# Graph network kernel: two of TensorE's semaphores raised by a drain instead of by the last matmul

## The chip, the cores and the metric

The kernel runs on one core of one Trainium2 chip. The metric is the device time of one execution in microseconds (us). Engines are named as in the profile: PE is TensorE (PEld its weight loads), DVE VectorE, ACT ScalarE, POOL GpSimd, SP SyncE.

## The reference

Four graph layers on one graph of 3,125 nodes (64 features each) and 100,000 edges sorted by their target, each behind a layer norm and added to a residual. The change touches only the first of the four, which is itself three transformer convolutions one after the other:

```
q = x @ Wq + bq;  k = x @ Wk + bk;  v = x @ Wv + bv;  e = edge_attr @ We
alpha = sum(q[dst] * (k[src] + e)) / sqrt(64)            # one number an edge
p = exp(alpha - segment_max(alpha, dst)[dst]);  w = p / segment_sum(p, dst)[dst]
agg = segment_sum((v[src] + e) * w, dst)
x = agg + x @ Ws + bs        # then relu, and a layer norm after the first two
```

The other three (ten steps of propagation, an edge convolution, and one attention layer) come after it and aren't touched.

## The kernel before

`conv(l)` computes one convolution. The edges are put into slots of 128 edges that all have their targets in one block of 128 nodes. Two slots are a batch (`BT = 2`); there are 415 batches (`NBAT`). The node rows of a slot are gathered by the source index with an indirect DMA that GpSimd issues (L569, one for each slot, so 830 in a convolution), the edge attributes come by SyncE's queue (L593), both into a ring of 57 batches (`RING`).

For each batch j there are two kinds of work, done by loops written out in Python:

- Scores. ScalarE makes a one-hot matrix from the batch's target rows (`one_hot_rows`, L617 and L620, semaphore `oht`). TensorE **expands** with it (`expand`, L684): 2 float32 matmuls spread the per-node factors `U` over the edges; each is executed as two passes, so a batch has four weight loads and four matmul records. Semaphore `pu` tells that the result is in PSUM. VectorE multiplies it with the gathered row (`product`, L793, semaphore `pr`), and ScalarE sums (L628, `ra`).
- Sums. When the weights of a window are known, VectorE builds weighted one-hot matrices (`weighted`, L813, in the third convolution L816 too; semaphore `woh`), TensorE **aggregates** (`aggregate`, L695: four passes again; in the third convolution four more at L699 for the 32 other edge attributes), and semaphore `bmm` tells that the sum is in PSUM. VectorE adds it to its block (`add`, L826).

The softmax needs a maximum over all edges of a node, so batches are handled in windows (`WIN_BATCHES`: eight of 45, then 30, 15 and 10). In step k of window w the scores of a batch of w and the sums of a batch of w-1 are worked on side by side; then comes the window's softmax, a serial exchange between VectorE, TensorE and ScalarE (L734 to L745). After the last window follow ten batches of sums alone. In the first two convolutions TensorE also counts sources (`count_sources`, L707: two small bfloat16 matmuls a batch, for the first 196 batches of each).

TensorE's order is that of the code: in each step `expand(j + 1)`, then the `aggregate` of a batch 45 earlier, then `count_sources(j)`. At every fifth `expand` it loads five block numbers from memory into registers (`row_values`, L86, TENSOR_LOAD). `expand(j)` waits for `oht` of j and for `pr` of j-2; `aggregate(j)` for `woh` of j and `add` of j-2. The two PSUM buffers of each kind alternate. Waiting for `pu`: VectorE's `product`, and ScalarE before it writes over a one-hot matrix (three buffers). Waiting for `bmm`: VectorE's `add` and `weighted`, and, 57 batches on, GpSimd's and SyncE's loads into the ring (`slot_free`).

Of the kernel before, what the change touches and what calls it, by code (L numbers as in the profile page):

```python
# [108 lines left out]
def build(nc, a, out):  # L109
# [8 lines left out]
    with ctx:  # L118
# [375 lines left out]
        def conv(l):  # L494
# [51 lines left out]
            def window_of(j):  # L546
                return next(w for w in range(NWIN) if j < sum(WIN_BATCHES[:w + 1]))
# [4 lines left out]
            with phase(nc, names) as (block, s):  # L552
# [108 lines left out]
                def _(pe):  # L661
                    for i in range(5):
                        if i:
                            pe.wait_ge(s["hc"], i)
                        for c in range(5):
                            ins = pe.transpose(ps[0:D + 1, 3072 + c * P:3072 + (c + 1) * P], H[:, 5 * i + c, 0:D + 1], identf[:, :])
# [4 lines left out]
                        for c in range(5):  # L671
                            o = 1536 * (i % 2) + 512 * (c // 2) + UW * (c % 2)
                            ins = pe.matmul(ps[:, o:o + UW], HT[i % 2][0:D + 1, c * P:(c + 1) * P], WU[l][0:D + 1, :],
                                            start=True, stop=True)
# [3 lines left out]
                    def expand(j, b):  # L678

                        pe.wait_ge(s["oht"], j + 1)  # L680
                        if j >= 2:
                            pe.wait_ge(s["pr"], j - 1)
                        for q in range(BT):
                            ins = pe.matmul(UPS[j % 2][:, q * AB:(q + 1) * AB], OHT[j % 3][:, q * P:(q + 1) * P],  # L684
                                            U[:, bass.ds(b, 1), :].rearrange("p a b -> p (a b)"), start=True, stop=True)
                        ins.then_inc(s["pu"], 1)

                    def aggregate(j):

                        pe.wait_ge(s["woh"], j + 1)  # L690
                        if j >= 2:
                            pe.wait_ge(s["add"], j - 1 + window_of(j - 2))
                        r = (BT * j) % R_SLOTS
                        for q in range(BT):
                            ins = pe.matmul(BPS[j % 2][:, 0:AB], WOH[j % 2][:, q], RING[:, r + q, D32:D32 + AB],  # L695
                                            start=q == 0, stop=q == BT - 1)
                        if last:
                            for q in range(BT):
                                ins = pe.matmul(BPS[j % 2][:, AB:CW], WOD[j % 2][:, q], RING[:, r + q, 0:D32],  # L699
                                                start=q == 0, stop=q == BT - 1)  # L700
                        ins.then_inc(s["bmm"], 1)

                    def count_sources(j):

# [8 lines left out]
                    def block_of(j):  # L713
# [3 lines left out]
                        return regs[0][j % REGS]  # L717

                    expand(0, block_of(0))
                    for w in range(NWIN + 1):  # L720
                        for ja, jb in steps(w):
                            for j in ja:
                                if j + 1 < NBAT:
                                    expand(j + 1, block_of(j + 1))
                            for j in jb:
                                aggregate(j)
                            for j in ja:
                                if hist and j < HIST:
                                    count_sources(j)
                        if w == NWIN:  # L730
                            break
                        n = WIN_N[w]
                        pe.wait_ge(s["ra"], sum(WIN_BATCHES[:w + 1]))
                        pe.transpose(LPS[0:n, :], AL[w % 2][:, 0:n], identf[:, :]).then_inc(s["turned"], 1)  # L734
                        pe.wait_ge(s["scanned"], w + 1)
                        pe.matmul(RPS[:, 0, 0:n], FW[0:n, P - 1:P], identf[0:n, 0:n], start=True, stop=True)
                        pe.matmul(RPS[:, 1, 0:n], MX[0:n, 0:1], identf[0:n, 0:n], start=True, stop=True).then_inc(s["ends"], 1)
                        pe.wait_ge(s["chained"], w + 1)
                        if w:
                            pe.matmul(EPS_, ONES[0:1, :], DL[:, 0:1], start=True, stop=True)  # L740
                        for q in range(2):
                            ins = pe.matmul(CPS[0:n, q:q + 1], FG[q][:, 0:n], identf[0:1, 0:1], start=True, stop=True)
                        ins.then_inc(s["spread"], 1)
                        pe.wait_ge(s["expd"], w + 1)
                        pe.transpose(TPS[:, 0:n], EX[0:n, :], identf[0:n, 0:n]).then_inc(s["pturned"], 1)  # L745
# [12 lines left out]
                    for i in range(5):  # L758
# [5 lines left out]
                        for c in range(5):  # L764
                            o = 2048 + 512 * (i % 2) + c * D
                            ins = pe.matmul(ps[:, o:o + D], AT[i % 2][:, c * P:(c + 1) * P], WVE[:, l], start=True, stop=True)
# [717 lines left out]
```

## Time and profile before

| | |
|---|---|
| median of 3 runs | 5499.32 us (5495.85 to 5506.85) |
| the profiled execution | 5511.02 us, its span 5509.2 us |
| three convolutions | about 103 to 3489 us of the span |
| PE, PEld busy | 69%, 58% of the span |
| DVE, ACT, POOL busy | 59%, 52%, 55% |
| mean granted TensorE clock | 0.758 of full speed |

All times in the trace count from the start of the span. [...]

### The profile page before, as it was taken

Reading aid. Unit: us, or ns where it says so; the run is one execution under the profiler, and the core shown is the slowest. Engines: PE = TensorE matmul, PEld = TensorE weight load, DVE = VectorE, ACT = ScalarE, POOL = GpSimd, SP = SyncE. Lnnn points to the kernel's source line nnn. Section 1 sums busy time; section 2 is a strip of 40 time slices with the busy share of each in tenths; the row PEclk is TensorE's granted clock in tenths of the full one; section 3 lists DMA queues with packets and bytes.
Section 4 is the critical chain, followed back from the end, with each engine's and each line's share of the span. In section 5 each row is a group of like instructions: output and inputs, shape, how many; then the busy total and the mean of one; then the engine's idle time right before and its main releaser. Section 6 shows DMA issues by size and latency. Waiting matters only on the chain. (4 is left out here: it accounts for less than half of the span.)

```text
span 5509.2 us, 94199 instructions
## 1 busy us (share of the span) xinstructions
PE 3785.8 (69%) x24422; PEld 3222.4 (58%) x24422; DVE 3261.4 (59%) x10010; ACT 2852.2 (52%) x9731; POOL 3008.4 (55%) x3366
## 2 busy tenths in 40 slices
PE   3666666656666666667878778466667999776465
PEld 2556555545555555557777777322225999765465
DVE  6566555565665555627766777666665333425775
ACT  0755566536655566356666554388884000005685
POOL 4777777747777777477777774488884000000000
PEclk8677777875777777758777787699998999865555
DMA  2444444424444444244444442000000000000001
GB/s 59 105 93 94 87 97 94 90 50 99 91 91 93 93 94 94 44 96 95 94 94 94 88 94 54 12 1 1 1 1 1 2 2 2 13 13 1 2 1 20
DMA packets 504578, 309.83 MB, mean 56 GB/s; under 512 B 430833, under 2 KB 431523, under 8 KB 504073
## 3 DMA queue, kind: packets, MB, share of 16 engines
q1 hardware_dynamic: 422921, 217.19, 15.6%
q0 software_dynamic: 81152, 86.78, 9.5%
q8 instruction: 211, 3.46, 0.3%
q14 instruction: 294, 2.41, 0.1%
HBM read 296.88 MB, written 6.82 MB: 55 GB/s over the span
## 5 line engine op out<-in xcount | busy, mean ns | idle before, releaser
L569 POOL DMA_INDIRECT arena<-node_table,arena x2490 | 2379.5, 956 | 869.3 <-issue 658.0
L684 PE MATMUL ps<-arena 128*128 x4980 | 1142.2, 367 | 445.4 <-DVE arena L793 336.9
L628 ACT ACTIVATE arena<-arena 128x129 f32<-128x129 f32 x2490 | 748.5, 301 | 985.5 <-DVE arena L793 975.3
L684 PEld LDWEIGHTS ps<-arena 128*128 128x128 f32 x4980 | 892.4, 253 | 540.6 <-issue 526.0
L695 PE MATMUL ps<-arena 128*128 128x129 f32 x4980 | 1037.0, 344 | 157.5 <-DVE arena L813 91.9
L793 DVE TENSOR_TENSOR arena<-ps,arena 128x258 f32<-128x258 f32 x1245 | 527.2, 423 | 859.0 <-DMA arena<-node_table,arena 767.0
L695 PEld LDWEIGHTS ps<-arena 128*128 128x128 f32 x4980 | 868.4, 246 | 236.9 <-DVE arena L813 133.2
L813 DVE TENSOR_SCALAR arena<-arena 128x128 f32<-128x128 uint16 x2490 | 889.5, 363 | 86.7 <-PE ps L699 32.7
L1078 PE MATMUL ps<-arena 128*128 128x192 bf16 x6875 | 590.7, 248 | 56.2 <-PEq L81 40.2
L1008 POOL TENSOR_SCALAR al<-arena 128x128 bf16<-128x128 uint16 x792 | 545.0, 698 | 147.3 <-PE ps L1034 113.9
L1078 PEld LDWEIGHTS ps<-arena 128*128 128x128 bf16 x6875 | 588.2, 98 | 58.5 <-issue 54.8
L617 ACT ACTIVATE arena<-arena 128x256 f32<-128x256 bf16 x1245 | 615.5, 494 | 0.0
L1017 DVE TENSOR_SCALAR arena<-arena 128x400 bf16<-128x400 uint16 x1584 | 440.4, 334 | 222.9 <-PE ps L1031 222.1
L1031 PE MATMUL ps<-arena,al 128*128 128x400 bf16 x1584 | 367.2, 357 | 281.8 <-POOL al L1008 174.3
L620 ACT ACTIVATE arena<-arena 128x256 f32<-128x256 f32 x1245 | 520.5, 418 | 39.6
L826 DVE TENSOR_TENSOR arena<-arena,ps 128x129 f32 (+1 forms) x1245 | 365.7, 294 | 176.0 <-issue 95.0
L628 ACT ACTIVATION_READ_ACCUMULATOR arena<-arena 128x1 f32 x2490 | 464.2, 186 | 0.0
L1031 PEld LDWEIGHTS ps<-arena,al 128*128 128x128 bf16 x1584 | 136.9, 102 | 503.1 <-POOL al L1008 335.7
L208 ACT ACTIVATE arena<-arena 128x25 f32<-128x25 f32 x4 | 0.9, 223 | 614.9 <-DVE arena L201 614.9
L816 DVE TENSOR_SCALAR arena<-arena 128x128 f32<-128x128 uint16 x830 | 300.4, 362 | 0.0
L1375 PE MATMUL ps<-arena 128*128 128x65 f32 x1250 | 268.0, 418 | 41.4 <-DVE arena L1419 41.4
L1375 PEld LDWEIGHTS ps<-arena 128*128 128x128 f32 x1250 | 267.0, 333 | 42.9 <-DVE arena L1419 42.9
(298 smaller groups left out, 3944.9 us busy)
## 6 DMA issues: line engine op xcount, KB each, us to landing
arena<-in_attr SPq DMA_DIRECT2D x1245, 96.0 KB, 3.5
arena<-slot_rows SPq DMA_DIRECT2D x249, 320.0 KB, 3.9
arena<-node_table,arena POOLq DMA_INDIRECT x2490
residual<-arena SPq DMA_DIRECT2D x3, 800.0 KB, 5.2
arena<-residual SPq DMA_DIRECT2D x3, 800.0 KB, 5.9
node_table<-arena SPq DMA_DIRECT2D x10, 165.0 KB, 2.9
arena<-in_x SPq DMA_DIRECT2D x2, 800.0 KB, 7.3
node_table<-arena SPq DMA_DIRECT2D x1, 825.0 KB
```

The costliest lines, as they stand in the source:

```text
L569: pool.indirect_dma_start(out=RING[:, t % R_SLOTS, XO:RW], out_offset=None, in_=xt_t[:, :], in_offset=bass.IndirectOffsetOnAxis(ap=IDX[:, ...
L617: act.activation(o, ROWB[r % 2][:, (j % 5) * BT * P:(j % 5 + 1) * BT * P], ACT.Square, bias=pid1, scale=-1.0)\
L620: act.activation(o, o, ACT.Relu, bias=1.0, scale=-1.0).then_inc(s["oht"], 1)
L628: ins = act.activation(PR[j % 3][:, q], PR[j % 3][:, q], ACT.Copy, accum_out=AL[w % 2][:, c:c + 1])
L684: ins = pe.matmul(UPS[j % 2][:, q * AB:(q + 1) * AB], OHT[j % 3][:, q * P:(q + 1) * P], U[:, bass.ds(b, 1), :].rearrange("p a b -> p (a b) ...
L695: ins = pe.matmul(BPS[j % 2][:, 0:AB], WOH[j % 2][:, q], RING[:, r + q, D32:D32 + AB], start=q == 0, stop=q == BT - 1)
L793: dve.tensor_tensor(PR[j % 3], UPS[j % 2].rearrange("p (a b) -> p a b", b=AB), RING[:, r:r + BT, D32:D32 + AB], ALU.mult).then_inc(s["pr"], 1)
L813: ins = dve.tensor_scalar(WOH[j % 2][:, q], iota1[:, 0:P], DZT[:, t:t + 1], PT[w % 2][:, c:c + 1], ALU.is_equal, ALU.mult)
L1008: ins = pool.tensor_scalar(OHL[t % 3][:, j], iota1[:, 0:P], LOF[:, t, j:j + 1], None, ALU.is_equal)
L1031: pe.matmul(WPS[t % 4], OHL[t % 3][:, j], OHK[(G4 * t + j) % 8], start=j == 0, stop=False).then_inc(s["used"], 1)
L1078: last = pe.matmul(ps[:, o + 256 * c:o + 256 * c + 3 * D], adj3[:, sx, bass.ds((d0 + c) * P, P)], g3[:, sx].rearrange("p a b -> p (a b)"), ...
L1375: last = pe.matmul(EO[:, c * (D + 1):(c + 1) * (D + 1)], XB[sx % 2][:, c * P:(c + 1) * P], Z[:, sx], start=sx == 0 and c == 0, stop=sx == ...
```

## The change

In `expand` and in `aggregate` the semaphore increment is taken off the last matmul and put on a drain instruction of TensorE that stands directly behind it. The increments, their number and all waits stay as they are, and no other instruction moves: each engine's other rows stand in the same order as before. There are two drains for each batch, 415 batches and three convolutions: 2,490 drain instructions more on TensorE. The increment of `count_sources` and those of the softmax stay on their matmuls.

```diff
--- before.py
+++ after.py
@@ expand(j, b)
                         for q in range(BT):
                             ins = pe.matmul(UPS[j % 2][:, q * AB:(q + 1) * AB], OHT[j % 3][:, q * P:(q + 1) * P],
                                             U[:, bass.ds(b, 1), :].rearrange("p a b -> p (a b)"), start=True, stop=True)
-                        ins.then_inc(s["pu"], 1)
+                        pe.drain().then_inc(s["pu"], 1)
@@ aggregate(j)
                             for q in range(BT):
                                 ins = pe.matmul(BPS[j % 2][:, AB:CW], WOD[j % 2][:, q], RING[:, r + q, 0:D32],
                                                 start=q == 0, stop=q == BT - 1)
-                        ins.then_inc(s["bmm"], 1)
+                        pe.drain().then_inc(s["bmm"], 1)
```

## Rows read from the trace of the kernel before

**Rows 1.** The timeline of POOL, 1245 to 1250 us: start, duration, what, idle before
```profile
1246.86 0.94 POOL L569 DMA_INDIRECT arena<-node_table,arena  x1 [0.30 <-issue]
1248.11 0.95 POOL L569 DMA_INDIRECT arena<-node_table,arena  x1 [0.30 <-issue]
```
**Rows 2.** The waits, 136 to 2470 us: total us, times, longest
```profile
DVE arena L793 <- DMA arena<-node_table,arena: 614.0, 449, 4.4
```
**Rows 3.** Line L826 in each convolution: ns min/median/max, first and last start
```profile
L826 DVE TENSOR_TENSOR arena<-arena,ps x415: 271/282/330, 233.0 to 1182.8; 128x129 f32 x139
...
L826 DVE TENSOR_TENSOR arena<-arena,ps x415: 272/282/309, 1352.3 to 2305.1; 128x129 f32 x139
...
L826 DVE TENSOR_TENSOR arena<-arena,ps x415: 302/315/325, 2476.1 to 3471.7; 128x161 f32 x139
```
**Rows 4.** Timeline of PE, 460 to 468 us, first convolution behind a softmax
```profile
462.55 1.23 PE L695 MATMUL ps<-arena 128*128 128x129 f32 x4
463.57 0.26 PE L707 MATMUL ps<-arena 128*128 128x25 bf16 x2
463.67 1.21 PE L684 MATMUL ps<-arena 128*128 x4
464.67 1.07 PE L695 MATMUL ps<-arena 128*128 128x129 f32 x4
465.53 0.26 PE L707 MATMUL ps<-arena 128*128 128x25 bf16 x2
465.63 1.21 PE L684 MATMUL ps<-arena 128*128 x4
```
**Rows 5.** Timeline of PE, 2699 to 2709 us, third convolution behind a softmax
```profile
2702.63 1.21 PE L684 MATMUL ps<-arena 128*128 x4
2703.63 1.07 PE L695 MATMUL ps<-arena 128*128 128x129 f32 x4
2704.49 0.90 PE L699 MATMUL ps<-arena 128*128 128x32 f32 x4
2705.21 1.21 PE L684 MATMUL ps<-arena 128*128 x4
...
2707.11 0.69 PE L684 MATMUL ps<-arena 128*128 x4
...
2708.45 0.70 PE L684 MATMUL ps<-arena 128*128 x4
```
**Rows 6.** Windows: stretch, length, busy us (records) of PE, PEld, DVE, ACT, POOL, granted clock
```profile
162.00:232.00 70.00, 42.25 (x191) 33.35 (x190) 30.17 (x106) 45.42 (x181) 52.93 (x57) 0.50 0.44 99
350.00:375.00 25.00, 17.80 (x135) 14.89 (x133) 19.85 (x77) 18.89 (x78) 18.91 (x21) 0.98 0.53 126
2590.00:2680.00 90.00, 79.03 (x478) 74.46 (x478) 66.86 (x239) 60.47 (x242) 68.33 (x72) 0.77 0.45 101
5010.00:5470.00 460.00, 272.85 (x1230) 263.45 (x1230) 330.38 (x429) 351.26 (x489) 0.00 (x0) 0.50 0.01 2
```
**Rows 7.** Timeline of PE, 96 to 103 us: the last matmuls of the first phase
```profile
95.70 3.87 PE L361 MATMUL ps<-identf,arena 99*128 99x99 f32 x27
```
**Rows 8.** Line L77, 97 to 103 us: TensorE's drain at that phase's end
```profile
L77 PEldq DRAIN  x1: 2412/2412/2412, 97.2 to 97.2; - x1
```
**Rows 9.** Line L81: drains of an idle TensorE, ns min/median/max
```profile
L81 PEldq DRAIN  x12: 8/13/13, 102.7 to 5508.8; - x12
```
**Rows 10.** Timeline of all engines, 1000 to 1012 us
```profile
1006.34 0.43 DVE L793 TENSOR_TENSOR arena<-ps,arena 128x258 f32<-128x258 f32 x1 [1.24 <-DMA arena<-node_table,arena]
...
1007.02 0.71 PE L684 MATMUL ps<-arena 128*128 x4
```
**Rows 11.** Line L86: block numbers loaded by TensorE's sequencer, ns min/median/max
```profile
L86 PEldq TENSOR_LOAD <-arena x267: 582/1233/5383, 134.3 to 4169.5; - x134
```
**Rows 12.** Timeline of PE, 335 to 348 us, around the softmax of window 1
```profile
338.10 0.26 PE L707 MATMUL ps<-arena 128*128 128x25 bf16 x2
...
346.03 1.22 PE L684 MATMUL ps<-arena 128*128 x4
```

## The prediction, written before the changed kernel had run

> **What bounds the kernel now.** I read the costliest groups first, then GpSimd's timeline. In each convolution GpSimd starts a gather every 1.25 us without a pause [rows 1]; a batch needs two, so 2.50 us, and 415 batches 1,037 us. The waits name the same: VectorE's product stands 614 us in the first two convolutions for gathered rows [rows 2]. From the first to the last addition a convolution takes 949.8, 952.8 and 995.6 us [rows 3].
>
> TensorE is the engine next behind. Its timeline right after a softmax shows its own pace, because gathered rows are then in store. At the clock of that stretch, an expansion starts at 463.67 and the next at 465.63: 1.96 us for a batch with its count [rows 4]. In the third convolution 2.58 us (2702.63 to 2705.21) and, a few us on, 1.34 us (2707.11 to 2708.45) at the other level [rows 5]. [...] Stretches in which the four-pass groups stand apart from each other stayed at 0.50 (162 to 232 us, where only expansions run; 5010 to 5470), one with groups back to back at 0.98, and a mixed one at 0.77 [rows 6]. So TensorE keeps up with GpSimd, at the low level only just, and it does so by running its groups into each other.
>
> **The change, part by part.** What is removed costs nothing and gives nothing: the increments are the same in number. What is added is 2,490 drains, two in each batch.
>
> *What a drain does.* At the end of the first phase a drain stands behind matmuls that end at 95.70 + 3.87 = 99.57 [rows 7]. It starts at 97.2, as soon as the sequencer gets to it, and ends at 97.2 + 2.41 = 99.6 [rows 8]: it holds TensorE's sequencer until the last matmul is out, and about 0.05 us more. A drain of an idle TensorE takes 13 ns [rows 9]. So the semaphore comes 0.05 us later, and, what weighs more, nothing behind the drain is issued before it ends: no weight load lies under running matmuls any more, and each group of passes starts from a standstill.
>
> *What a standstill costs.* At 1.2 GHz a group of four passes takes 1.23 us from standstill to its end (462.55), while in a stream the next group starts 0.86 us after it (464.67 to 465.53) [rows 4]. At 2.4 GHz the group from standstill takes 0.71 us [rows 10]. To the 1.23 come the drain's 0.05 and the issue of what is behind it. VectorE's product ends at 1006.77 and the expansion that waited for it starts at 1007.02 [rows 10]: 0.25 us for a wait, a register operation and the first weight load. An aggregation has one instruction less ahead of it; my estimate is 0.16 us, about two thirds. The bounds of this issue cost are 0 (if the sequencer fetches ahead under the drain) and 0.25 for both.
>
> *The groups at 1.2 GHz.* Expansion 0.25 + 1.23 + 0.05 = 1.53 us. Aggregation 0.16 + 1.23 + 0.05 = 1.44 us; in the third convolution L699's passes end 0.69 us behind those of L695 (2704.70 and 2705.39) [rows 5], so 2.13. With a count ahead of the expansion 1.60 rather than 1.53, since the small matmuls start 0.10 us ahead of it [rows 4] and there is one wait more under them.
>
> *A thing that was hidden.* Every fifth expansion is preceded by a load of block numbers of 1.23 us in the sequencer [rows 11]. Today the queue of matmuls issued ahead covers much of it. Behind a drain it stands bare: with its issue 1.28 us in five batches, 0.26 for each.
>
> *The step.* First two convolutions: 1.53 + 1.44 + 0.26 = 3.23 us (3.30 with a count). Third: 1.53 + 2.13 + 0.26 = 3.92 us. All are above GpSimd's 2.50 us, so TensorE becomes the bound, GpSimd will stand in front of a full ring, and there is nothing left to catch up with. The other engines stay below it: per batch VectorE and ScalarE are busy well under 2.5 us now.
>
> *Which clock.* This decides the size. With drains, every group stands apart, as in the stretches that stayed at 0.50 [rows 6], and the stretch behind a softmax starts at 0.50 too [rows 4]. Today it is the run of groups into each other that lifts the clock there. I take 1.2 GHz through all three convolutions.
>
> *The sum.* The softmax of a window lasts 7.7 us of TensorE's time (338.36 to 346.03) [rows 12] and is as long after. Window 0 has expansions only (1.53 + 0.26 = 1.8 us, less than the gathers' 2.5): no change.
>
> First and second convolution, windows 1 to 7: 315 x 3.23 + 151 x 0.07 (batches with a count) + 7 x 7.7 = 1,082 us. Window 8, 45 aggregations and 30 expansions with their loads: 45 x 1.44 + 30 x 1.79 + 7.7 = 126. Window 9: 30 x 1.44 + 15 x 1.79 + 7.7 = 78. Window 10: 15 x 1.44 + 10 x 1.79 + 7.7 = 47. The last ten: 14. Together 1,347, and 1,344 from the first addition to the last; against 949.8 and 952.8 [rows 3] that is +394 and +391.
>
> Third: 315 x 3.92 + 54 = 1,289; windows 8 to 10 157, 98 and 58; the last ten 21. Together 1,623, less the first step 1,619, against 995.6 [rows 3]: +623.
>
> The sum is +1,408 us. The profiled execution took 5511.0 us, 11.7 above the median; 5,499 + 1,408 = 6,907, and I say 6,910. With an issue cost of 0 the 370 expansions and 415 aggregations that lie on the path in each convolution give back 3 x (370 x 0.25 + 415 x 0.16) = 477 us: 6,430. With 0.25 us for both and a drain of 0.10 they add 3 x (415 x 0.14 + 370 x 0.05) = 230: 7,140. Those are the ends of this case.
>
> [...]
>
> **The rivals.**
> *The clock stays at 2.4 GHz.* Then the groups are 0.25 + 0.71 + 0.05 = 1.01 and 0.92 us, and 1.28 for the aggregation of the third convolution. The step is 2.19 us in the first two: below 2.50, hidden behind the gathers. Only windows 8 to 10 and the last ten, where gathers run out, grow, by about 30 us each. In the third it is 1.01 + 1.28 + 0.26 = 2.55, and the same sum gives 1,075, +80. In all +140: 5,640. For it: no gap between groups would be longer than about half a us, outside the softmax. Against it: 460 us at 0.50 with TensorE busy 59% of the time, and 70 us at 0.50 with 60% [rows 6].
> [...]
> *The clock goes up and down as now.* About half of the time at either level lies half-way: 5,499 + (1,408 + 140)/2 = 6,270. For it: the mean is 0.77 in a stretch of today's steps [rows 6]. Against it: there the groups touch.
> *Not slower.* The drain could retire at once, as the idle ones do in 13 ns [rows 9]; then the weight loads still run ahead, the step stays under 2.50 us and the gathers hide it: 5,500. This decides only if the step stays below 2.50 us at whichever clock. Against it: the drain behind matmuls ends where they do [rows 7, 8]. A gain I exclude: a semaphore can't come earlier than its last matmul.
> *Costlier still.* VectorE's own loads and the wait on two PSUM buffers, today in slack, might line up with TensorE's standstills and add some 0.25 us to 1,110 steps: 7,190 and above.
>
> **How the numbers follow.** Chances: 1.2 GHz throughout 0.68 (6,430 to 7,140, likeliest 6,910); up and down 0.15; costlier 0.07; 2.4 GHz 0.06; not slower 0.04. The range 6,200 to 7,200 holds the first, the upper half of the second and part of the third. A measurement of this kernel tells 0.2% (11 us) from no change. Slower by more has all cases but the last: 0.96; within 0.2% 0.03; faster 0.01.
>
> **What would show it.** Right: a granted clock of about 0.50 from 140 to the end of the third convolution; gathers that wait for L695's drain; 2,490 drains on TensorE of 0.5 us or more; additions 3.2 us apart in the first two convolutions and 3.9 in the third; loads of L86 that start at a drain's end. The prediction is wrong if the clock is above 0.6 in the windows of 45, if weight loads still start ahead of a drain's end, or if VectorE's product still waits for gathers.

## The result, and the profile after

The changed kernel takes 6903.68 us in the median of 8 runs (6900.49 to 6905.9), beside 5502.13 us for the kernel before in 8 runs on the same chip: ratio 1.2544, 95% interval 1.2531 to 1.2558. The profiled execution has a span of 6904.2 us, 1,395.0 more than before.

The prediction and the expectations call the two levels of TensorE's clock 1.2 and 2.4 GHz. The profile gives the granted clock as a share of full speed, 0.50 and 1.0, and so does this text from here on; no run shows a frequency. Four matmuls of 400 bfloat16 columns (L1031) show the two levels in the kernel before: the matmul behind them starts 0.68 us after the first of them at 1.0 (4001.21 to 4001.89) and 1.34 us after it at 0.50 (4065.32 to 4066.66), so 2.35 and 1.19 columns a ns.

```profile
4000.00:4004.00 4.00, 2.83 (x15) 1.10 (x13) 3.16 (x12) 3.90 (x13) 3.96 (x7) 1.00 0.00 0
4064.00:4067.00 3.00, 3.00 (x10) 1.17 (x8) 2.41 (x8) 1.32 (x4) 1.21 (x2) 0.50 0.00 0
```

```profile
4001.21 0.84 PE L1031 MATMUL ps<-arena,al 128*128 128x400 bf16 x4 [0.40 <-POOL al L1008]
4001.89 0.33 PE L1034 MATMUL ps<-arena,identb 128*128 x1
...
4065.32 1.54 PE L1031 MATMUL ps<-arena,al 128*128 128x400 bf16 x4
4066.66 0.54 PE L1034 MATMUL ps<-arena,identb 128*128 x1
```

Where the time went is seen from VectorE's additions, L826, from the first to the last in each convolution; these are three answers, one for each convolution, with the columns of [rows 3]:

```profile
L826 DVE TENSOR_TENSOR arena<-arena,ps x415: 275/282/314, 233.2 to 1566.3; 128x129 f32 x139
...
L826 DVE TENSOR_TENSOR arena<-arena,ps x415: 276/282/305, 1737.5 to 3070.8; 128x129 f32 x139
...
L826 DVE TENSOR_TENSOR arena<-arena,ps x415: 309/316/325, 3241.7 to 4867.1; 128x161 f32 x139
```

That is 1,333.1, 1,333.3 and 1,625.4 us, so +383.3, +380.5 and +629.8: 1,393.6 of the 1,395.0. So all but 1.4 us of the loss is in the three loops with the drains, between the first and the last window.

GpSimd no longer sets the pace. First the page's line for the gathers, then the row of its waits by line, from the view of line L569:

```profile
L569 POOL DMA_INDIRECT arena<-node_table,arena x2490 | 2404.9, 966 | 1943.9 <-PEq L701 1323.6
```

```profile
  DVE arena L793: 34.0, 18
```

Its gathers now wait 1,324 us for L701, which is the drain behind the aggregation, since the ring is full. VectorE's product, which waited 614 us for gathered rows in two convolutions alone [rows 2], now waits 34 us for them in all three (the second row: who waited for the gathers). Instead it waits for the other drain, as the waits of the stretch with the convolutions say:

```profile
POOL arena L569 <- PEq L701: 1323.6, 943, 15.0
DVE arena L813 <- PEq L701: 1141.0, 1135, 3.7
DVE arena L793 <- PEq L686: 839.6, 901, 2.9
```

TensorE's step, first convolution in the middle of a window (timeline of PE, to be laid beside [rows 4]):

```profile
601.29 1.20 PE L695 MATMUL ps<-arena 128*128 128x129 f32 x4 [0.27 <-issue]
602.58 0.23 PE L707 MATMUL ps<-arena 128*128 128x25 bf16 x2
602.83 1.23 PE L684 MATMUL ps<-arena 128*128 x4
604.29 1.20 PE L695 MATMUL ps<-arena 128*128 128x129 f32 x4 [0.23 <-issue]
```

Before, a group started while the one ahead of it was still on its way. Now the expansion ends at 604.06 and the aggregation starts at 604.29. Each group has its full 1.20 to 1.23 us, and a step is 3.00 us (601.29 to 604.29) instead of 1.96. The weight loads wait as well: the drain behind the expansion starts at 602.86 and ends at 604.08, and the first weight load of the aggregation starts at 604.26. In the timeline of PEld:

```profile
602.83 0.93 PEld L684 LDWEIGHTS ps<-arena 128*128 128x128 f32 x4
604.26 0.93 PEld L695 LDWEIGHTS ps<-arena 128*128 128x128 f32 x4 [0.50 <-issue]
```

In none of the 2,490 drains does a weight load of another group start. The third convolution (beside [rows 5]):

```profile
4062.04 1.23 PE L684 MATMUL ps<-arena 128*128 x4 [0.34 <-issue]
4063.50 1.20 PE L695 MATMUL ps<-arena 128*128 128x129 f32 x4 [0.23 <-issue]
4064.49 0.90 PE L699 MATMUL ps<-arena 128*128 128x32 f32 x4
4065.73 1.23 PE L684 MATMUL ps<-arena 128*128 x4 [0.34 <-ACT arena L620]
```

3.69 us a step, with 0.23 us of standstill ahead of the aggregation and 0.34 ahead of the expansion. A step with a load of block numbers (timeline of PE at the end of window 3):

```profile
676.24 0.23 PE L707 MATMUL ps<-arena 128*128 128x25 bf16 x2
677.79 1.22 PE L684 MATMUL ps<-arena 128*128 x4 [1.32 <-issue]
```

The expansion starts 1.55 us behind the count instead of 0.25 (602.58 to 602.83): the load adds 1.30. The drains and loads by line, ns min/median/max:

```profile
L686 PEldq DRAIN  x1245: 1050/1225/1227, 136.0 to 4832.2; - x178
...
L701 PEldq DRAIN  x1245: 1015/1205/1930, 230.1 to 4865.1; - x178
...
L86 PEldq TENSOR_LOAD <-arena x267: 582/1232/5382, 134.3 to 5564.5; - x134
```

And the clock, with the columns of [rows 6], for the three convolutions from first to last addition, and the page's line of it in 40 slices:

```profile
233.00:1566.00 1333.00, 1004.31 (x3544) 763.69 (x3544) 596.95 (x2068) 562.57 (x2233) 705.51 (x729) 0.50 0.29 64
1737.00:3071.00 1334.00, 1004.99 (x3547) 763.86 (x3545) 597.37 (x2069) 564.32 (x2235) 705.74 (x730) 0.50 0.29 64
3242.00:4867.00 1625.00, 1258.18 (x4899) 1097.94 (x4898) 751.65 (x2595) 562.08 (x2232) 705.12 (x728) 0.50 0.24 52
```

```profile
PEclk8555555555555555555555555555699989986555
```

TensorE's granted clock stays at 0.50 in 4,292 us of loops, although it is counted as busy for 75 to 77% of that time. The lengths of its groups say the same: 1.20 to 1.23 us, where a group from standstill takes 0.71 [rows 10] with the granted clock at 1.00 (1006.90 to 1008.00). So does the single matmul of L684 and L695: none is under 422 ns, where the shortest before took 272.

### The profile page after: what moved, and what is told of

Same layout as the page of the kernel before. It is cut to its first block and busy times, and to the rows that moved or that the text cites. A ratio compares the mean times of both kernels' runs of the same rounds, so it can differ in the third digit from the quotient of the medians.

```text
span 6904.2 us, 96689 instructions
## 1 busy us (share of the span) xinstructions
PE 5029.9 (73%) x24422; PEld 4022.2 (58%) x24422; DVE 3354.0 (49%) x10010; ACT 2873.8 (42%) x9731; POOL 3033.1 (44%) x3366
## 5 line engine op out<-in xcount | busy, mean ns | idle before, releaser
L569 POOL DMA_INDIRECT arena<-node_table,arena x2490 | 2404.9, 966 | 1943.9 <-PEq L701 1323.6
L684 PE MATMUL ps<-arena 128*128 x4980 | 1525.3, 461 | 595.4 <-issue 286.2
L695 PE MATMUL ps<-arena 128*128 128x129 f32 x4980 | 1494.6, 455 | 303.6 <-issue 272.1
L684 PEld LDWEIGHTS ps<-arena 128*128 128x128 f32 x4980 | 1159.8, 323 | 819.9 <-issue 784.0
L695 PEld LDWEIGHTS ps<-arena 128*128 128x128 f32 x4980 | 1160.7, 323 | 631.2 <-issue 467.6
L1031 PE MATMUL ps<-arena,al 128*128 128x400 bf16 x1584 | 366.5, 356 | 282.0 <-POOL al L1008 176.4
L826 DVE TENSOR_TENSOR arena<-arena,ps 128x129 f32 (+1 forms) x1245 | 367.2, 295 | 369.8 <-issue 205.3
L1031 PEld LDWEIGHTS ps<-arena,al 128*128 128x128 bf16 x1584 | 136.8, 102 | 502.6 <-POOL al L1008 335.1
L699 PEld LDWEIGHTS ps<-arena 128*128 128x128 f32 x1660 | 405.7, 334 | 0.0
L699 PE MATMUL ps<-arena 128*128 128x32 f32 x1660 | 374.1, 366 | 0.0
```

The lines of the kernel that those rows point to most:

```text
L569: pool.indirect_dma_start(out=RING[:, t % R_SLOTS, XO:RW], out_offset=None, in_=xt_t[:, :], in_offset=bass.IndirectOffsetOnAxis(ap=IDX[:, ...
L1031: pe.matmul(WPS[t % 4], OHL[t % 3][:, j], OHK[(G4 * t + j) % 8], start=j == 0, stop=False).then_inc(s["used"], 1)
```

## The experiments

All gains and losses are against runs of the kernel before on the same chip. "First to last addition" is the stretch of L826 in the profiled execution, for the three convolutions.

| | median us | ratio to before, 95% | first to last addition, us |
|---|---|---|---|
| before | 5502 | | 949.8, 952.8, 995.6 |
| changed | 6904 | 1.2544 (1.2531 to 1.2558) | 1333.1, 1333.3, 1625.4 |
| drain without semaphore | 6875 | 1.2488 (1.2464 to 1.2512) | 1324.0, 1327.4, 1613.3 |
| wait instead of drain | 6576 | 1.1945 (1.1922 to 1.1969) | 1211.8, 1227.0, 1503.5 |
| drain at expansion only | 5850 | 1.0628 (1.0607 to 1.0648) | 955.4, 955.4, 1325.4 |
| drain at aggregation only | 6019 | 1.0929 (1.0907 to 1.0951) | 1002.2, 1001.0, 1418.5 |
| block numbers ahead of the drain | 6668 | 1.2109 (1.2088 to 1.213) | 1255.2, 1254.8, 1547.4 |
| two drains for each one | 7111 | 1.2916 (1.2893 to 1.2938) | 1396.9, 1398.1, 1688.0 |
| changed, expansion twice | 7015 | 1.276 (1.2722 to 1.2797) | 1328.3, 1351.0, 1691.9 |
| both of: numbers ahead, expansion twice | 6268 | 1.1355 (1.1317 to 1.1394) | 1086.3, 1097.9, 1591.7 |
| before, expansion twice | 5511 | 1.0012 (1.0001 to 1.0022) | 951.3, 953.0, 992.4 |
| before, numbers early | 5501 | 0.9991 (0.9982 to 1.0) | |
| before, filler matmuls | 5498 | 0.9995 (0.9987 to 1.0004) | |

### Is it the late semaphore?

```diff
-                        pe.drain().then_inc(s["pu"], 1)
+                        ins.then_inc(s["pu"], 1)
+                        pe.drain()
```
and the same for `bmm`.

> Increments back on the last matmuls, the two drains kept behind them. Theory (the drain's price is that TensorE's sequencer stands still until the matmuls are out, so that every group of passes starts from a standstill at 1.2 GHz): nothing changes but a semaphore that comes some 0.02 us earlier; 6,890 to 6,905 us, clock 0.50 in the convolutions. Rival (the consumers pay, because the semaphore comes late): the time of before, 5,500 us.

6,874.65 us, clock 0.50 in the loops. With the increments back on the matmuls all but 0.6 points of the 25.4% stay. The consumers' later semaphore is not the price. The 0.6 points are some 30 us, or 0.013 us for each of about 2,355 groups on the path (785 in each convolution). That is more than I expected: the time lies 15 us below my range.

### Is it the drain instruction, or the standstill?

```diff
                         ins.then_inc(s["pu"], 1)
+                        pe.wait_ge(s["pu"], j + 1)
```
and `pe.wait_ge(s["bmm"], j + 1)` behind the aggregation; no drain anywhere.

> No drain at all: increments on the last matmuls, and behind each group TensorE waits for its own semaphore. Theory (standstill, however it is made): as with the drains, plus one wait instruction of 0.05 us and its issue for each of about 785 groups a convolution, so 6,900 to 7,100 us at clock 0.50. Rival (the drain instruction itself is what costs, by flushing something or by dropping the clock): about 5,500 to 5,700 us.

6,575.56 us: between the two. Both expectations miss, mine by over 300 us. Its timeline of PE, third convolution:

```profile
4060.82 0.90 PE L700 MATMUL ps<-arena 128*128 128x32 f32 x4
4061.87 1.23 PE L684 MATMUL ps<-arena 128*128 x4 [0.15 <-PE ps L700]
4063.15 1.23 PE L696 MATMUL ps<-arena 128*128 128x129 f32 x4
4064.18 0.90 PE L700 MATMUL ps<-arena 128*128 128x32 f32 x4
4065.23 1.23 PE L684 MATMUL ps<-arena 128*128 x4 [0.15 <-PE ps L700]
```

The groups are as with drains, but the matmuls ahead of an expansion end at 4061.72 and it starts 0.15 us later, not 0.34; the aggregation 0.05 us behind the expansion (4063.10 to 4063.15), not 0.23. I had thought of the wait as one more instruction. The trace has no record at the two added lines, L687 and L703, and the whole kernel has 94,628 records beside 94,199 before: 429 more, for 2,490 waits. The step is 3.36 us. So of the 1.11 us that the drains add to the third convolution's step of 2.58 us at clock 0.50 (3.69), 0.78 come from the standstill as such, and 0.33 from the drain. In the changed kernel's trace the sequencer's own records (PEldq) come behind each drain's end, between 4060 and 4064 us: EVENT_SEMAPHORE of L692, 51 ns, ahead of the aggregation, and EVENT_SEMAPHORE of L682, 51 ns, with FUSED_REGOPS of L684, 55 ns, ahead of the expansion. In the whole it is 1,068 us of about 1,400 without a single drain. They hold more than the lost overlap: the load of block numbers stands bare here too, and the clock is down. The third convolution and a stretch of the first:

```profile
3013.00:4193.00 1180.00, 1001.23 (x3829) 862.34 (x3830) 581.37 (x1981) 479.41 (x1902) 620.24 (x641) 0.50 0.28 63
231.00:1030.00 799.00, 671.94 (x2407) 504.79 (x2405) 406.79 (x1407) 391.75 (x1553) 509.15 (x525) 1.00 0.33 76
```

The second row has a granted clock of 1.00, but TensorE's timeline in that stretch says otherwise:

```profile
503.97 1.23 PE L696 MATMUL ps<-arena 128*128 128x129 f32 x4
505.26 0.23 PE L709 MATMUL ps<-arena 128*128 128x25 bf16 x2
506.77 1.23 PE L684 MATMUL ps<-arena 128*128 x4 [1.27 <-issue]
508.05 1.23 PE L696 MATMUL ps<-arena 128*128 128x129 f32 x4
```

Its groups have the 1.23 us of clock 0.50, not the 0.71 of 1.0, and the matmuls of L696 in this stretch have a median of 422 ns (1,021 of them). (The 1.27 us ahead of the expansion are a bare load of block numbers.) So the profile's granted clock can be wrong for a whole convolution, and the length of a group settles it. In the kernel with two drains below it is 1.00 in the first two convolutions with groups of 1.20 to 1.22 us. One execution of the changed kernel lists a mean of 0.941 at 6904.11 us where the others have 0.59 at the same time.

### One drain at a time

The first of these leaves the aggregation as before, the second the expansion:

```diff
-                        ins.then_inc(s["pu"], 1)
+                        pe.drain().then_inc(s["pu"], 1)
```
```diff
-                        ins.then_inc(s["bmm"], 1)
+                        pe.drain().then_inc(s["bmm"], 1)
```

> Drain behind the expansion alone. One standstill in a step. Theory at 1.2 GHz: first two convolutions 0.16 + 1.23 + 0.86 + 0.10 + 0.05 = 2.40 us with a count, 2.30 without, the load of block numbers under the aggregation; that is below the 2.50 us of the gathers, so only +30 to +75 us each. Third: 0.16 + 1.23 + 0.86 + 0.86 + 0.05 = 3.16 us, above 2.50, about +330 us. In all 5,890 to 5,980, likeliest 5,930 us. Rival (each drain has its price, and the prices add): about half of the 1,404 us, 6,200.

> Drain behind the aggregation alone. Theory at 1.2 GHz: first two convolutions 0.25 + 1.23 + 0.86 + 0.05 + 0.26 for the bare load = 2.65 us (2.74 with a count), just above the gathers: +30 us each if the clock goes to 2.4 GHz at times, +180 if it never does. Third: 0.25 + 1.23 + 0.86 + 0.69 + 0.05 + 0.26 = 3.34 us, +410. In all 5,970 to 6,280 us, likeliest 6,050, so more than the expansion's drain, and the two gains over before together less than the 1,404 us of both. Rival (prices add): 6,200 to 6,300 here and 6,200 to 6,300 there.

5,850.22 and 6,019.18 us. The first is 40 us below my range, the second in it. The losses are 343 and 512 us, 855 together, against about 1,400 for both: they don't add. In the third convolution I had +330 and +410, and it is +329.8 and +422.9. In the first two the expansion's drain costs 5.6 and 2.6 us, less than the 30 expected, the aggregation's 52 and 48. The windows 1 to 7 of the first convolution and a stretch of the third, first with the drain at the expansion, then at the aggregation:

```profile
231.00:1030.00 799.00, 585.30 (x2913) 484.44 (x2914) 471.22 (x1679) 477.95 (x1917) 605.51 (x635) 0.70 0.41 93
2590.00:3400.00 810.00, 717.97 (x2965) 648.90 (x2964) 434.86 (x1541) 369.06 (x1464) 467.26 (x483) 0.50 0.31 70
```

```profile
231.00:1030.00 799.00, 552.59 (x2903) 455.79 (x2902) 465.76 (x1674) 476.76 (x1909) 606.39 (x633) 0.74 0.40 93
2590.00:3400.00 810.00, 650.68 (x2805) 615.52 (x2806) 426.64 (x1454) 349.57 (x1386) 453.74 (x469) 0.50 0.29 67
```

In the first two convolutions one standstill in a step mostly fits under the gathers' 2.50 us and the clock still rises at times (0.70 and 0.74); with the changed kernel's two it does neither. In the third even one standstill goes with 0.50 throughout. The price of a drain isn't a number: it is small as long as the step stays below the pace of the gathers, and in full once it is above.

### The load that had been hidden

```diff
+                        if (j + 1) % REGS == 0 and j + 1 < NBAT:
+                            regs[0] = row_values(nc, ET.PE, brow, j + 1, REGS, NB - 1)
                         pe.drain().then_inc(s["pu"], 1)
```
in `expand(j)`, with the load taken out of `block_of`.

> The changed kernel with the load of five block numbers moved: issued behind the matmuls of the expansion before, ahead of its drain, so that it lies under running matmuls. Theory (the load stood bare behind a drain, 1.29 us in each step that has one, 83 in a convolution of which about 74 on the path): -1.29 x 74 x 3 = -286 us, 6,620 us, clock still 0.50. Rival (the load was already under the count's matmuls or another wait): no change, 6,900.

6,668.36 us, about 235 less than the changed kernel and still at clock 0.50. The mechanism holds. It gave back less than the 286 us expected, since about a quarter of the loads had cost only half as much (steps of 3.64 us among those of 4.28), and a step with the load moved still takes 3.08 us where others take 2.99.

### What a second drain costs

```diff
+                        pe.drain()
                         pe.drain().then_inc(s["pu"], 1)
```
and the same for `bmm`.

> The changed kernel with a second drain ahead of each of the two. It prices a drain that finds TensorE idle: theory 0.013 us and its issue of some 0.05 us, for 785 groups a convolution on the path, so +100 to +200 us, 7,000 to 7,100. Rival (a drain has a large price of its own besides the wait for the matmuls): doubling it brings several hundred us, 7,400 or more.

7,111.1 us, +207: 0.088 us for each of about 2,355 groups, for a drain that finds TensorE idle. That is just above what I expected (+100 to +200) and far from the rival. The instruction is not dear; what it waits for is.

### The clock

The two matmuls of each expansion are issued twice, which leaves the result as it is:

```diff
-                        for q in range(BT):
+                        for q in (0, 1, 0, 1):
                             ins = pe.matmul(UPS[j % 2][:, q * AB:(q + 1) * AB], OHT[j % 3][:, q * P:(q + 1) * P],
```

> The changed kernel with the two matmuls of every expansion issued twice into the same place: same result, four more passes in a group, 4,980 passes more in all. Theory (the clock sets the size, and it stays at 1.2 GHz because the groups stand apart): longer groups lift the granted clock to 2.4 GHz for most of the windows; the step is then 1.01 + 0.45 + 0.92 + 0.26 = 2.64 us in the first two and 3.0 in the third, about 6,050 us in all (5,950 to 6,400): more work and yet 12% faster than the changed kernel. Rival (the time is that of the standstills and of the passes, whichever clock): 0.86 us more for each of about 370 expansions on the path in each convolution, 6,904 + 950 = 7,860 us at clock 0.50.

7,015.24 us. Neither holds: I had 6,050, the rival 7,860. Two stretches of its first convolution:

```profile
290.00:365.00 75.00, 58.00 (x397) 45.20 (x396) 45.94 (x169) 42.65 (x170) 54.49 (x57) 1.00 0.38 92
1137.00:1275.00 138.00, 103.79 (x526) 85.07 (x524) 54.84 (x177) 66.88 (x266) 82.14 (x86) 0.77 0.32 75
```

The clock does rise with longer groups, to 1.00 for 75 us, but it doesn't stay there. From the starts of its groups I counted the steps of windows 1 to 7 without a load: 2.40 us at the upper level, 3.85 us at the lower. It was the share of time at the upper level that I had wrong, not the steps. In all, the extra passes made this kernel 111 us slower than the changed one. Next I took the bare load out of this kernel, as above:

> The expansion done twice, as in the run before, and the load of block numbers moved ahead of the drain, so that no step has the bare 1.29 us in it. In the run before, a step without a load took 2.40 us while the clock was at 2.4 GHz and 3.85 us at 1.2 GHz. Theory (the clock sets the size; the bare load was one of the things that let it fall): 2.4 GHz for 0.75 of the windows' time or more, so 5,780 (always) to 6,250 us, likeliest 6,000: about 650 us less than the same kernel without the 4,980 extra passes (6,668). Rival (the clock falls for another reason and the extra passes only cost): 6,650 to 6,800, which is the run before less the load; and with no gain of clock at all 6,668 + 950 = 7,620.

6,268.16 us (five runs, 6,211 to 6,394; the profiled execution is the longest of them). The runs differ as their mean granted clock does, from 0.812 in the shortest to 0.78 in the longest. That is 18 us above the theory's upper end, and 400 us less than the same kernel without the 4,980 extra passes (6,668). Windows 1 to 7 of its first and of its third convolution:

```profile
231.00:1074.00 843.00, 652.63 (x4136) 520.75 (x4135) 480.45 (x1654) 480.19 (x1903) 607.66 (x639) 0.93 0.39 88
2760.00:4013.00 1253.00, 1034.29 (x5087) 921.29 (x5087) 589.61 (x1982) 479.71 (x1903) 621.54 (x642) 0.65 0.26 60
```

and its steps in these two, in the timeline of PE:

```profile
602.81 0.68 PE L697 MATMUL ps<-arena 128*128 128x129 f32 x4 [0.23 <-issue]
603.57 0.21 PE L709 MATMUL ps<-arena 128*128 128x25 bf16 x2
603.83 1.15 PE L684 MATMUL ps<-arena 128*128 x8
605.21 0.68 PE L697 MATMUL ps<-arena 128*128 128x129 f32 x4 [0.23 <-issue]
```

```profile
3000.98 1.20 PE L697 MATMUL ps<-arena 128*128 128x129 f32 x4 [0.23 <-DVE arena L818]
...
3005.53 1.20 PE L697 MATMUL ps<-arena 128*128 128x129 f32 x4 [0.23 <-issue]
```

At the upper level a step with both drains and twelve long passes takes 2.40 us and hides behind the gathers: the first convolution is at 1,086 us where the same kernel without the extra passes had 1,255. At the lower level the same program's step in the third takes 4.55 us (3000.98 to 3005.53). But the 0.65 of the third is a mean over windows of which some were at the lower level and some at the upper, such as 1 and 5:

```profile
2760.00:2957.00 197.00, 171.94 (x692) 154.38 (x691) 79.80 (x265) 66.55 (x265) 97.67 (x102) 0.50 0.24 56
3545.00:3667.00 122.00, 95.68 (x690) 83.92 (x688) 77.65 (x263) 66.54 (x264) 82.75 (x86) 0.99 0.39 85
```

The same 45 batches take 197 us at 0.50 and 122 at 0.99. The level weighs more than any single term of the step, and work that does nothing can pay for it, as it did here and not in the run before. The control is the same extra passes without a drain:

> Control for the two kernels with the expansion done twice: the kernel before, no drain, with the same 4,980 extra passes. Theory: in the stream four passes more cost 0.86 us at 1.2 GHz and 0.45 at 2.4 GHz; the passes touch each other, the clock goes to 2.4 GHz for most of the windows and the step (1.4 to 1.8 us) stays under the gathers' 2.50 in the first two convolutions; only the last windows of the third, where TensorE bounds, grow by 0.45 us for each of some 25 expansions. 5,500 to 5,530 us, clock in windows 1 to 7 above the 0.77 of before. Rival (extra passes cost what they take): +415 to +1,060 us.

5,510.9 us, ratio 1.0012; in its first convolution:

```profile
231.00:1030.00 799.00, 576.04 (x4173) 528.06 (x4173) 463.58 (x1677) 478.09 (x1917) 605.79 (x635) 0.88 0.41 93
```

So the passes alone are nearly free, as expected, and the 757 us between this kernel and the one at 6,268 come from the drains (the place of the load, the other difference, is worth nothing without drains, as the next run shows).

### Is there something to gain on the kernel before?

> The kernel before, no drain, with the load of block numbers issued behind the matmuls of the expansion before instead of ahead of the expansion that uses them. Theory (gathers of 2.50 us a batch bound windows 1 to 7, TensorE only the last windows of the third convolution): -10 to 0 us, 5,490 to 5,500. Rival (the load is bare there as well and slows the catching up): no more than 30 us faster, or slower by as much if it now delays the aggregation.

5,500.93 us beside 5,506.80, ratio 0.9991 (0.9982 to 1.0): nothing that can be told from no change.

```diff
+                    def filler(w):
+                        if last and w >= 7:
+                            for _ in range(4):
+                                pe.matmul(ps[:, 3072:3072 + P], identf[:, :], identf[:, :], start=True, stop=True)
```
called ahead of the waits for `scanned`, `chained` and `expd` of a softmax.

> The kernel before, no drain; in the last four softmaxes of the third convolution TensorE fills each of its three waits with four matmuls of the identity into a PSUM bank that nothing reads. Theory (in windows 9 and 10 TensorE bounds, and stands at 0.68 and 0.59 of the clock because it comes out of the softmax at 1.2 GHz): 2.4 GHz from the start of those windows, 20 to 30 us less, 5,475. Rival (the bound there is VectorE or the gathers): no change, 5,500, or up to 5 us more for the fillers.

5,498.28 beside 5,500.66 us, ratio 0.9995 (0.9987 to 1.0004). The clock of the third convolution's windows 9 and 10 did go up, from 0.68 and, in window 10, 0.62:

```profile
3345.00:3410.00 65.00, 54.39 (x351) 51.76 (x352) 50.63 (x193) 25.44 (x101) 32.35 (x34) 0.79 0.27 57
3410.00:3440.00 30.00, 23.48 (x186) 21.62 (x184) 25.32 (x99) 11.93 (x51) 0.00 (x0) 0.96 0.00 1
3440.00:3458.00 18.00, 16.47 (x75) 16.07 (x75) 11.60 (x43) 0.00 (x0) 0.00 (x0) 0.50 0.00 1
```

The last sums, the third row, are at 0.50 even so (0.55 before).

In the profiled execution windows 8 to the end are 8 us shorter, not 20 to 30, and the medians don't show it. No version beat the kernel before.

## Why the prediction was right, point by point

Forecast 6,910 us, measured 6,904; the range 6,200 to 7,200 held it. The sum was +1,408, the spans say +1,395.

- **A drain holds the sequencer until the matmuls are out.** Right. The two drains have medians of 1.225 and 1.205 us. I took 0.05 us from the last matmul's end to the drain's end; the records of the changed kernel show about 0.02 there (aggregation ends at 604.29 + 1.20 = 605.49, its drain at 605.51). The signs named for it came: weight loads and loads of L86 start only behind a drain's end, the loads of L86 0.10 us behind it.
- **A group starts from a standstill, 1.23 us at the lower level.** Right: behind a drain a group lasts 1.20 to 1.23 us in the changed kernel's trace, and the run without drains but with a standstill shows 1,068 us without a drain, the bare load and the lower clock included.
- **Issue behind a drain, 0.25 and 0.16 us.** Both were too small, but only by hundredths: with the drain's end they measure 0.34 and 0.23, where I had 0.30 and 0.21.
- **The load stands bare, 0.26 us a batch.** Mis-sized. It is 1.30 us in most steps that have one, as said, but about 0.65 in some; taking it away gave 235 us and not 286. I also had a step with a count 0.07 us longer than one without; they are alike, 3.00 and 2.99.
- **Steps of 3.23 (3.30) and 3.92 us against the gathers' 2.50.** Over a whole window they come to 3.15 and 3.83 from product to product, and the softmax took 8.0 instead of 7.7 us. The errors have opposite signs. Hence +383 and +381 rather than +394 and +391, and +630 rather than +623. The parts fit too, from the first product of a window to that of the next: windows 1 to 7 of the first convolution took 1,073.5 us, window 8 126.8 and window 9 77.7, forecast 1,082, 126 and 78; in the third 1,295.6, 158.9 and 99.0, forecast 1,289, 157 and 98.
- **TensorE becomes the bound, GpSimd waits before a full ring.** Right: 1,324 us of waits for L701.
- **The lower level (the prediction's 1.2 GHz) throughout.** Right: no run shows the frequency, but the granted clock is 0.50 in all three loops, so both rivals with a higher clock (the upper level, and up and down as before) fell. It carries most of the sum: with the upper level the same program would be near 5,640 by my working, and the kernel with extra passes shows the step of 2.40 us that goes with it. It was argued from two stretches only, and the reason, that every group stands apart, isn't the whole of it: in the kernel with the numbers ahead and the expansion twice the gap of 0.23 us ahead of each aggregation is there, and the first convolution has 0.93. In part this was luck. The gaps in these loops were short: outside the softmax none between groups is over 1.82 us. How busy TensorE has to be for the upper level isn't shown here: it was counted busy for 75 to 77% of these loops and stayed at 0.50.
- **Not slower, because a drain retires at once.** Fell; only a drain of an idle TensorE is cheap (0.088 us with its issue). **Costlier by coupled waits.** Fell: most steps without a load are 2.99 and 3.69 us, and the time is 6,904, not 7,190.

What stays open is what exactly sets the level. The runs show that standstills go with the lower one, with drains or without (0.50 in the first convolution of the changed kernel, 0.75 in that of the kernel before from 231 to 1030 us; with waits nearly all groups had the length of the lower level), and that longer groups go with the upper one (0.88 instead of 0.75 without drains, 0.93 instead of 0.50 with drains and the numbers ahead); they don't show which gap or which length decides. In the kernel with the numbers ahead and the expansion twice the windows of the third convolution lay between 0.50 and 0.99, where the first had 0.93 in all. Its step has L699's four passes of 32 columns in it, which start as far apart as those of 129 (0.21 us), and the gap of 0.34 us ahead of each expansion; that either is the cause wasn't tried.

## What to carry to other kernels

A drain or a wait on one's own semaphore behind each small group of matmuls costs the overlap of the next weight load and the issue behind it. In the third convolution's step of two such groups it was 0.78 us at clock 0.50 with waits and 1.11 with drains. It was nearly free (5.6 and 2.6 us in a convolution) only where the engine's step stayed below what bounds the kernel. Ask then what else the queue was hiding (a register load of 1.23 us) and what the gaps do to the granted clock: with two drains in a step it stayed at half for whole loops, where a group takes 1.23 us and not 0.71. Leave the increment on the last matmul; where TensorE must wait for its own matmuls, a wait on the semaphore that they raise was cheaper here than a drain (6,576 us against 6,875).

## What the runs showed of the hardware that I had not expected

- A wait on TensorE's own semaphore let the next group start 0.05 us (aggregation) and 0.15 us (expansion) behind the last matmul; with a drain it was 0.23 and 0.34.
- 4,980 extra matmul passes made a drained kernel faster, from 6,668 to 6,268 us, with a mean granted clock of 0.80 instead of 0.59, once the load of block numbers was moved; before that they made it slower, 6,904 to 7,015. Without drains they cost 0.12% (0.01 to 0.22%).
- The same step, 12 long passes with two drains, takes 2.40 us at the upper level and 3.85 at the lower, and one program can run one convolution at 0.93 of the clock and the next but one at 0.65, with single windows at 0.50 and at 0.99.
- The granted clock of a profile can be wrong: with waits and with two drains each, 1.00 stood over stretches whose groups took 1.20 to 1.23 us, as they do at 0.50, and not the 0.71 of 1.0. The length of a known group is the check.
